# Reordering the opening and the first chunk of the last stage of a three-stage Mamba and feed-forward kernel

**Profiler page.** One profiled execution on the slowest core, in us unless ns is written; L12 is line 12 of the kernel. 1 busy time (PEld: TensorE's weight loads), 2 busy tenths in 40 slices (PEclk: granted clock), 3 DMA queues, 4 the chain that ended last, 5 costly groups with the idle time before them and its releaser, 6 DMA issues. The chain is left out here.

```text
span 4453.1 us, 48998 instructions
## 1 busy us (share of the span) xinstructions
PE 4166.3 (94%) x14186; PEld 2461.5 (55%) x14186; DVE 3676.1 (83%) x4321; ACT 3171.4 (71%) x5821; POOL 3138.2 (70%) x1550
## 2 busy tenths in 40 slices
PE   2999999995999999999999999999999759999999
PEld 1777777774444444444444444444444238888887
DVE  5888888884899999999999999999999744444443
ACT  1666666664899999999999999999999611211111
POOL 0111111110899999999999999999999767777772
PEclk9999999997999999999999999999999879999999
DMA  5566566666576576656665766576656445555550
GB/s 187 190 203 207 186 208 212 214 205 196 152 191 189 155 184 185 184 155 186 187 181 156 193 186 172 158 197 188 168 168 181 142 157 162 169 163 175 176 166 30
DMA packets 581176, 786.71 MB, mean 177 GB/s; under 512 B 102800, under 2 KB 305936, under 8 KB 579368
## 3 DMA queue, kind: packets, MB, share of 16 engines
q1 hardware_dynamic: 570344, 762.57, 58.4%
q10 hardware_dynamic: 10560, 20.97, 1.3%
HBM read 540.17 MB, written 245.18 MB: 176 GB/s over the span
## 5 line engine op out<-in xcount | busy, mean ns | idle before, releaser
L965 POOL TENSOR_TENSOR q<-g,cc 128x1024 f32<-128x1024 f32 x1024 | 2394.6, 2371 | 139.7 <-DVE g L1105 120.6
L1105 DVE TENSOR_TENSOR_SCAN g<-dd,carry,ps_a 128x512 f32<-128x512 f32 x2048 | 2400.3, 1253 | 40.2 <-ACT ps_a L987 24.5
L1045 PE MATMUL ps_y<-q,w_s 128*128 128x512 f32 x4096 | 2098.4, 593 | 24.4 <-POOL q L965 12.7
L987 ACT ACTIVATE ps_a<-dt_s,small 128x512 f32<-128x512 f32 x2048 | 1501.7, 733 | 5.4 <-DVE g L1105 5.4
L976 ACT ACTIVATE dd<-ps_d 128x512 f32<-128x512 f32 x2048 | 1287.7, 629 | 74.7 <-PE ps_d L1032 51.7
L1032 PE MATMUL ps_d<-dm,xk 99*128 99x512 f32 x2048 | 1119.1, 547 | 63.7 <-ACT dd L976 25.9
L1032 PEld LDWEIGHTS ps_d<-dm,xk 99*128 99x128 f32 x2048 | 384.0, 188 | 1223.0 <-ACT dd L976 957.7
L1045 PEld LDWEIGHTS ps_y<-q,w_s 128*128 128x128 f32 x4096 | 778.6, 191 | 184.7 <-issue 59.3
L353 POOL TENSOR_TENSOR xnt_lo<-xnt_f,xnt_hi 128x512 fp32r<-128x512 f32 x64 | 112.5, 1758 | 557.1 <-ACT xnt_hi L378 557.1
L499 PE MATMUL ps_r_f<-xnt_hi,w_hi 128*128 128x512 f32 x1024 | 418.5, 409 | 13.8 <-DVE w_lo L672 13.8
L499 PE MATMUL ps_r_f<-xnt_lo,w_hi 128*128 128x512 f32 x1024 | 402.9, 393 | 0.0
(11 more groups left out here) (162 smaller groups left out, 4439.5 us busy)
## 6 DMA issues: line engine op xcount, KB each, us to landing
w_s<-w_d SPq DMA_DIRECT2D x256, 512.0 KB, 3.8
xk<-xt_d SPq DMA_DIRECT2D x768, 132.0 KB
xt_d<-xt_f SPq DMA_DIRECT2D x256, 256.0 KB, 3.1
cc<-c_d SPq DMA_DIRECT2D x128, 512.0 KB, 11.3
dm<-band_d SPq DMA_DIRECT2D x192, 264.0 KB
xs_d<-xs_f SPq DMA_DIRECT2D x128, 256.0 KB, 2.5
zs_d<-zs_f SPq DMA_DIRECT2D x128, 256.0 KB, 3.0
dt_d<-lg_f SPq DMA_DIRECT2D x32, 1024.0 KB, 6.5
```

The costliest lines, as they stand in the source:

```text
L965: pool.tensor_tensor(q[:, s % QB:s % QB + 2, :], g[:, s % GB:s % GB + 2, :], rows, ALU.mult).then_inc(s_q, 2)
L987: act.activation(ps_a[:, s % AB, :], dt[:, blk % DTB, :], ACT.Exp, scale=small[:, blk % MD, S_A + n:S_A + n + 1]).then_inc(s_a, 1)
L1045: pe.matmul(ps_y[:, blk % 2, :], w[:, half % WB, at:at + P], q[:, s % QB, :], start=(n == 0), stop=(n == NS - 1)).then_inc(s_n, 1)
L1105: dve.tensor_tensor_scan(g[:, s % GB, :], dd[:, m % 2, n, :], ps_a[:, s % AB, :], carry[:, m, n:n + 1], ALU.add, ALU.mult).then_inc(s_g, 1)
```

**Starting point.**

| what | value |
|---|---|
| median of 3 runs | 4456.3 us (4453.71 to 4458.13) |
| profiled execution, its span | 4454.84 us, 4453.1 us |
| PE, DVE, ACT, POOL busy | 94%, 83%, 71%, 70% |
| 0 to 80 us: PE busy | 6.33 of 80 us |
| 20 to 60 us: DMA | 318 and 307 GB/s in the two halves |
| 100 to 125 us: PE busy | 25.00 of 25 us |
| 1060 to 1110 us (first to second stage): PE busy | 10.13 of 50 us |
| 3530 to 3600 us (second to last stage): PE busy | 11.74 of 70 us |
| 3950 to 4453 us: PE busy | 494.27 of 503 us |

**Task.**

```python
xn = layernorm(x) * ln_gamma + ln_beta
x_ssm, z = split(xn @ W_in.T)                       # 1024 channels each
x_ssm = silu(causal_conv(x_ssm, 4 taps))            # per channel
xp = x_ssm @ W_xproj.T;  B, C = xp[..., 1:17], xp[..., 17:33]
dt = softplus(xp @ W_dt.T + b_dt) + 0.001
A = -exp(A_log)
for t:  dA = exp(A * dt_t)
        h = clip(dA * h + (1 - dA) / (A + 1e-8) * B_t * x_t, -10, 10)
        y_t = sum_n(C_t * h) + D_param * x_t
x = x + (y * silu(z)) @ W_out.T
xf = layernorm(x)
s = softmax(xf @ W_gate);  w = top2(s) / sum(top2(s))
x = x + xf @ W_shared.T + routed(w, xf @ W_expert.T) + bias
```

**Change tried.**

`setup` is gone. The first transfer is x; W_in comes in four quarters, each split as it lands, and the small parameters are computed behind that. The zeros of `w_d` and the bands are written from a 132-element tile in the first twelve chunks of `front`, the diagonals by four-byte elements one chunk later, and the fill of the first band and the gathering of boundary rows also move into `front`. The plain transposed x (`xnt`) has one buffer where it had two. `-exp(A_log)` and the clip limits stay in SBUF for the scan. In `ffn`, chunk 0's xs, y and zs come in pairs of channel tiles to places of their own, VectorE subtracts its lower y pair by pair behind ScalarE's upper halves, and TensorE projects the first half of the channels of all four row tiles before the second half. The allocation order of tiles is changed so that large ones start at multiples of 512 bytes in each partition. B's and C's rows come in one transfer of four copies instead of three transfers.

```diff
-                for e in range(2):
-                    for h in range(2):
-                        sp.dma_start(band_d[e, h, 0:1, :], zeros[0:1, :]).then_inc(s_zero, 16)
-                        sp.dma_start(band_d[e, h, 1:CH + 1, :].rearrange("(s p) n -> p s n", p=P),
-                                     bcast(zeros[:, 0:1], [(0, SUB), (1, BAND)])).then_inc(s_zero, 16)
-                for m in range(MD):
-                    sp.wait_ge(s_w, m + 1)
-                    sp.dma_start(w_d[m, :, :], w[:, m % 2, :]).then_inc(s_wo[m % 2], 16)
-                for i in range(2):
-                    sp.wait_ge(s_wo[i], 16 * MD // 2)
-                sp.wait_ge(s_zero, 16 * (6 * BATCH + 8))
...
-                for m in range(MD):
-                    e = m % 2
-                    if m >= 2:
-                        dve.wait_ge(s_wo[e], 16 * (m // 2))
-                    step(dve.tensor_tensor(w[:, e, W_DIAG:W_DIAG + NS * P].rearrange("p (n k) -> p n k", n=NS),
-                                           bcast(ident[:, :], [(0, NS), (1, P)]),
-                                           bcast(inv[:, m, :], [(1, NS), (0, P)]), ALU.mult))
-                    step(dve.tensor_copy(w[0:NS, e, W_INVT:W_INVT + P], ps[:, m, :]))
-                    step(dve.tensor_scalar(w[:, e, W_BIG + S_A:W_BIG + S_A + NS], ea[:, m, :], -1.0, None, ALU.mult))
-                    step(dve.tensor_copy(w[:, e, W_BIG + S_D:W_BIG + S_D + 1], d_par[:, m:m + 1]))
-                    step(dve.tensor_scalar(w[:, e, W_BIG + S_LIM:W_BIG + S_LIM + NS], an[:, m, :], 10.0, None, ALU.mult))
-                    dve.sem_inc(s_w, 1)
...
+        xnt = sb("xnt_f", [P, CH], c=c)
...
+        raw_win = [t[:, h * XHALF:(h + 1) * XHALF, :].rearrange("p m t -> p (m t)") for t in (v, lg) for h in range(2)]
...
+        def plain(ch, q):
+
+            return conv[:, 0, :] if ch == 0 and q % 2 else xnt[:, :]
...
+                def clear_band(i):
+
+                    e, h = i // 2, i % 2
+                    sp.dma_start(band_d[e, h, 0:1, :].rearrange("o (j n) -> o j n", n=ZEROS),
+                                 bcast(zeros[0:1, 0:1], [(0, BAND // ZEROS), (1, ZEROS)])).then_inc(s_zero, 16)
+                    sp.dma_start(band_d[e, h, 1:CH + 1, :].rearrange("(p s) n -> p (s n)", p=P).rearrange("p (j n) -> p j n", n=ZEROS),
+                                 bcast(zeros[:, 0:1], [(0, SUB * BAND // ZEROS), (1, ZEROS)])).then_inc(s_zero, 16)
+
+                def clear_diagonal(m, h):
+
+                    sp.dma_start(w_d[m, :, bass.ts(h, NS * P // 2)].rearrange("p (n k) -> p n k", k=P),
+                                 bcast(zeros[:, 0:1], [(0, NS // 2), (1, P)])).then_inc(s_zero, 16)
+
+                def fill_diagonal(m):
+
+                    whole = w_d[m, :, :]
+                    sp.dma_start(bass.AP(tensor=whole.tensor, offset=whole.offset, ap=[(W_PITCH + 1, P), (P, NS)]), inv[:, m, :],
+                                 allow_slow_non_contiguous=True).then_inc(s_diag, 16)
...
                 load_x(0)
-                for stage, at in ((v, 0), (lg, KD // 2)):
-                    sp.dma_start(stage[:, :, :].rearrange("p m t -> p (m t)").rearrange("p (k n) -> p k n", n=2 * DI),
-                                 t_in["W_inT"][at * P:(at + KD // 2) * P, :].rearrange("(k p) n -> p k n", p=P))\
-                        .then_inc(s_wt, 16)
+                for dst, src in ((a_log, t_in["A_log"].rearrange("(m p) n -> p m n", p=P)),
+                                 (gamma[:, :], t_in["ln_gamma"]), (beta[:, :], t_in["ln_beta"])):
+                    sp.dma_start(dst, src).then_inc(s_gb, 16)
+                for k in range(KD):
+                    sp.dma_start(raw_win[k], t_in["W_inT"][k * P:(k + 1) * P, :]).then_inc(s_wq[k], 16)
+                for dst, src in ((taps[:, :, :], t_in["conv_w"].rearrange("(m p) k -> p m k", p=P)),
+                                 (cbias[:, :], t_in["conv_b"]),
+                                 (bdt[:, :], t_in["b_dt"])):
+                    sp.dma_start(dst, src).then_inc(s_wt, 16)
                 for r in range(3):
                     sp.dma_start(raw_dt[r * NX:(r + 1) * NX, :], t_in["W_dtT"]).then_inc(s_wt, 16)
                     sp.dma_start(w_xp[:, :, r * NX:(r + 1) * NX], t_in["W_xprojT"].rearrange("(k p) n -> p k n", p=P))\
                         .then_inc(s_wt, 16)
-                for dst, src in ((gamma[:, :], t_in["ln_gamma"]),
-                                 (beta[:, :], t_in["ln_beta"]),
-                                 (taps[:, :, :], t_in["conv_w"].rearrange("(m p) k -> p m k", p=P)),
-                                 (cbias[:, :], t_in["conv_b"]),
-                                 (bdt[:, :], t_in["b_dt"])):
-                    sp.dma_start(dst, src).then_inc(s_wt, 16)
-                sp.wait_ge(s_lo, 3)
+                load_x(1)
+                sp.wait_ge(s_pool, 1)
+                clear_edges()
+                sp.wait_ge(s_lo, KD + 1)
...
+                    if 0 < ch <= MD:
+                        sp.wait_ge(s_zero, 16 * (EDGES + 2 * ch))
+                        fill_diagonal(ch - 1)
+                    if ch == MD + 4:
+                        sp.wait_ge(s_bto, 32)
+                        sp.wait_ge(s_zero, 16 * (EDGES + 2 * MD + 8))
+                        fill_first_band()
                     store_zs(ch, 6)
                     store_turned(ch, 6)
                     load_x(ch + 2)
+                    if ch < MD:
+                        clear_diagonal(ch, 0)
+                    elif ch < MD + 4:
+                        clear_band(ch - MD)
                     store_zs(ch, 7)
                     store_turned(ch, 7)
+                    if ch < MD:
+                        clear_diagonal(ch, 1)
...
+                for b in range(BATCH):
+                    gather_ahead(b)
+                sp.wait_ge(s_diag, 16 * (4 + MD + 2 + BATCH))
...
-                        if ch * KD + q >= 2:
-                            act.wait_ge(s_xl, ch * KD + q - 1)
-                        for dst in (xnt[:, q % 2, :], xnt_hi[:, ch % 2, q, :]):
+                        if ch > 0:
+                            act.wait_ge(s_xl, ch * KD + q)
+                        elif q >= 2:
+                            act.wait_ge(s_xl, q - 1)
+                        for dst in (plain(ch, q), xnt_hi[:, ch % 2, q, :]):
...
+                def upper_win(k):
+
+                    act.wait_ge(s_wq[k], 16)
+                    act.activation(w_hi[:, k, :], raw_win[k], ACT.Copy).then_inc(s_hi, 1)
+
+                act.wait_ge(s_gb, 48)
+                act.activation(ea, a_log, ACT.Exp).then_inc(s_ea, 1)
+                upper_win(0)
+                scale_xnt(0, 0)
+                scale_xnt(0, 1)
+                upper_win(1)
+                scale_xnt(0, 2)
+                scale_xnt(0, 3)
+                upper_win(2)
+                upper_win(3)
+                act.wait_ge(s_wt, 9 * 16)
...
+                            if ch == 0:
+                                pe.wait_ge(s_lo, q + 1)
...
+                def lower_win(k):
+
+                    dve.wait_ge(s_hi, k + 1)
+                    dve.tensor_tensor(w_lo[:, k, :], raw_win[k], w_hi[:, k, :].bitcast(F32), ALU.subtract).then_inc(s_lo, 1)
...
-                fill_band(0)
-                sp.dma_start(small[:, :, :], w_d[:, :, W_BIG:W_COLS].rearrange("m p s -> p m s"),
-                             allow_slow_non_contiguous=True).then_inc(s_sm, 16)
                 load_x(0, 0)
-                sp.wait_ge(s_band, 32)
...
+        xs0 = [xs[:, m, :] if m < XRING else y_lo[:, m, :].bitcast(F32) for m in range(MD)]
+        xs0_pairs = [xs[:, 0:2, :], xs[:, 2:4, :], y_lo[:, 4:6, :].bitcast(F32), y_lo[:, 6:8, :].bitcast(F32)]
+        zs0_pairs = [t[:, k:k + 2, :, :].rearrange("p k s t -> p k (s t)").bitcast(F32) for t in (t_hi, t_lo) for k in (0, 2)]
...
+                def load_pair(j):
+
+                    at, t = slice(2 * j, 2 * j + 2), bass.ds(1, CH)
+                    for dst, src in ((xs0_pairs[j], xs_d[0, at, :, t]), (y[:, at, :], y_d[0, at, :, bass.ts(0, CH)]),
+                                     (zs0_pairs[j], zs_d[0, at, :, bass.ts(0, CH)])):
+                        sp.dma_start(dst, src.rearrange("m p t -> p m t")).then_inc(s_y[j], 16)
+
+                def load_weights(i, name, r0):
+
+                    sp.dma_start(parts[i][0], t_in[name][r0:r0 + HALF * P, :].rearrange("(k p) n -> p k n", p=P))\
+                        .then_inc(s_wt[i], 16)
+
                 load_rows(0)
+                sp.dma_start(raw_inv, invt_d).then_inc(s_wt[0], 16)
                 sp.dma_start(d_par[:, :], t_in["D_param"]).then_inc(s_dp, 16)
-                load_first(0)
-                load_y(0)
+                load_pair(0)
+                load_pair(1)
+                load_weights(1, "W_outT", 0)
+                load_pair(2)
+                load_pair(3)
+                load_weights(2, "W_outT", HALF * P)
                 load_x(0)
```

(119 more changed lines are left out.)

258 lines of the change are left out of this document (91 added, 167 removed).

**Effect.** Faster: a run takes 2.3% less time than it did.

The changed kernel takes 4353.56 us (median of 4 runs, 4352.36 to 4355.76) against 4457.22 us of the kernel before on the same chip. The ratio is 0.9769, with a 95% interval of 0.9757 to 0.9781: 103.7 us faster. The two profiled executions are 4454.84 and 4355.76 us long, with spans of 4453.1 and 4353.9 us.

| stretch (us) | before | after | difference |
|---|---|---|---|
| start to first convolution (VectorE) | 99.89 | 33.58 | -66.3 |
| from there to the start of the last group of TensorE's projections in the first stage | 952.6 | 962.4 | +9.8 |
| from there to ScalarE's last copy of y in the scan | 2478.5 | 2469.9 | -8.6 |
| from there to the end | 922.1 | 888.0 | -34.1 |

What follows compares the result with a forecast made beforehand. TensorE was taken to pace the first and last stages, the vector engines the scan between, so earlier starts are gained in full if nothing inside grows: 4456 - 62 - 4 - 28 + 5 = 4367 us, range 4345 to 4395.

Steps and rivals of the forecast that it cites:

- The opening: Start to first projection: x goes out at about 1 us instead of 48.75 and the chain shrinks; 62 us gained.
- the first projection itself: First matmul work of the first stage: expected at about 31 us against 93.83 us before.
- Stalls of the first stage: First stage: zeros and 16384 four-byte diagonal writes share the stores' queue, plain xnt has one buffer; 5 us lost.
- The scan's start: Between first stage and scan: band fill moves into the first stage, boundary-row gathering joins its end; 4 us net gain.
- The last stage: Its first chunk: pairs loaded directly and split as they come, half the rows projected first; 28 us gained.
- The loss: Last stage's first chunk: a few of the 32 us earlier start lost in waits for the second half, leaving 28.
- Tile addresses: Changed tile addresses in SBUF: taken as neutral, no time in the sum.
- The way in which the time was said to end on the other side: First 12 chunks' zs stores held 8 us each, scan's GpSimd products 1% slower: 120 us back, about 4480; slower 0.02.

**Why the prediction was right, and which of its terms were not.**

The forecast of 4367 us in a range of 4345 to 4395 us holds the measured 4353.6 us. It rested on four terms and on the view that TensorE or the vector engines fill the stages, so that an earlier start is kept. That view was right: the two profiled spans, 4453.1 and 4353.9 us, differ by 99.2 us, and the main cause, 66.3 us of it, is that the first convolution starts at 33.58 us instead of 99.89 us, because x is asked for at 0.74 us instead of 48.75 us and the chain behind it is shorter. The reverse was tried: a kernel in which x landed 34.5 us later took 40.0 us more.

- The opening, forecast at 62 us: 66.3 us measured at the first convolution. x landed 48.3 us earlier, and the chain from there took 27.2 us instead of 45.2 us. That the order of x and the zeros is behind the larger part of this was tried by itself: with all zeros put ahead of x again, in pieces of kilobytes, x landed 34.5 us later, and the kernel took 4393.6 us. The other 13.8 us of x's earlier landing belong to what else stood ahead of x and went away with it (the staging of weights through VectorE, and the waits that closed that block); they were not taken apart. Of the 18.0 us of the chain, 10.0 us are the wait of the first transpose of x for all weights and small parameters, which is gone. The term that was mis-sized is the first projection itself, forecast at 31 us: it starts at 21.7 us, since each quarter of W_in lets it go, but then it waits for the later quarters, 3.2 us at once, and only the convolution tells when the stage is under way.
- Stalls of the first stage, forecast at 5 us: 9.8 us measured. Three causes had been named: the zeros, the four-byte diagonal writes, and the single buffer for the plain transposed x. The zeros are not the main part of it: with all of them taken out of the stage, its stretch between the second and the last norm was still 848.0 and 851.9 us, against 850.9 us with them and 841.6 us before. Six more runs with zeros inside the stage gave 849.4 to 858.3 us (and one with all tiles shifted by 64 bytes 860.1 us), so what the zeros cost there is within that spread. TensorE waited 8 us more for VectorE. Whether the diagonal writes, the single buffer or the changed order of the tiles does it was not tried, and the cause stays open.
- The scan's start, forecast at 4 us of gain: 8.6 us between the last projection of the first stage and the scan's last copy, and not where it was looked for. The step of the prediction that failed is here. It took the move of the band fill (3.94 us) as kept whole, and so gave the gathering of the boundary rows no price where it went to; and it did not see that gathering as a wait where it came from. The first scan instruction came 1.4 us later behind the first stage, not 4 us earlier, since the closing wait for the gathering costs more than the band fill saved. But the scan lost a wait: before, the sync queue stood for that gathering in the midst of the first loads, and GpSimd waited 12.3 us for c's rows. With the gathering alone put back, the first scan instruction came 30.9 us behind the last group of projections (34.2 us before the change, 35.5 us after it), so what moved out of the scan's start had saved 3.3 us and the gathering cost 4.6 us. In the same run this wait was 12.2 us again, the scan took 2417.6 us from first to last product instead of 2405.8 us, and the kernel 4359.5 us.
- The last stage, forecast at 28 us: 34.1 us. The mechanism was put down as loading y directly in pairs, splitting it in pairs on the way and projecting half of the channels first, 32 us for the first output projection of which 4 us would be lost again. The splitting and the order are 14.1 us of it: with one copy, GpSimd's subtractions and whole row tiles, but with the new loads, the stage took 902.1 us against 888.0 us, and 922.1 us before. Of the other 20.0 us, 12.1 us lie ahead of the first output projection (52.5 us behind the scan's last copy in that run, 64.6 us before), where the new loads let VectorE start on y 14.8 us behind that copy instead of 25.9 us. About 8 us lie between the first and the last output projection (790.8 us in that run, 798.6 us before), where the matmuls that read y took 389 ns instead of 396 ns; no term had these. The loss was undersized as well: with whole row tiles alone put back, the first output projection came 12.3 us later, but the stage was only 3.7 us longer, so some 8.6 us of the early start are lost. That the 8 us which no term had made up for this was luck. The order of the halves and the engine that subtracts do little by themselves: with GpSimd doing the subtractions pair by pair the kernel took 4354.8 us, and with whole row tiles 4357.4 us. What is left of the 14.1 us, about 10 us, is the work in pairs; this is a difference, not a run of its own.
- Tile addresses, taken as neutral: so they were for the scan against the addresses before, since with the gathering put back it took 2417.6 us, and 2415.8 us before. But this was luck rather than insight. A shift by 64 bytes took the kernel to 4414.0 us, one by 256 bytes left it at 4356.9 us.

The sum of the profiled spans is 66.3 - 9.8 + 8.6 + 34.1 = 99.2 us; the medians differ by 103.7 us. The four terms were forecast as 62 - 5 + 4 + 28 = 89 us, so three were too low by 4 to 6 us each, and the stalls were too low by 5 us the other way. The way in which the time was said to end on the other side, stores held back by the diagonal writes by 8 us in each of twelve chunks and slower GpSimd products, did not come: the first stage lost 9.8 us in all inside, and the products took 2374 ns against 2371 ns.

**What to carry to other kernels.**

Where the first input stands behind housekeeping in a queue, the time from the start to its landing is the first thing to read, and its order is cheap to change; but moved housekeeping has to be priced in the pieces in which it is written. With the zeros ahead of x in pieces of kilobytes, x landed 34.5 us later than in the changed kernel, with those in pieces of 512 and 528 bytes 87.5 us later; inside the first stage the small pieces cost nothing that stands out of the spread. A wait in the queue that issues loads is to be looked for in the engines that use those loads later, not at the line where it stands. After any change to the list of tiles, test one shift of all addresses: it costs one line, and here 64 bytes took back 60 of the 104 us that the change had gained.

**What the runs showed of the hardware.**

Where in SBUF a tile starts matters to the transfers: 64 bytes past a multiple of 512 the kernel took 4414.0 us, at 0 and 256 bytes 4353.6 and 4356.9 us. In the scan, TensorE's waits for the rows of x rose from 5.3 to 41.6 us, and the queue's share of the DMA engines between 1200 and 3300 us from 64.5% to 66.7%, with slightly fewer bytes moved. The Trainium skill's page "DMA: Bandwidth & Descriptors", section "How a descriptor splits into AXI transactions", says that a piece that does not begin at a multiple of 256 bytes fetches from the multiple below and pays for the unused bytes. The difference between the two shifts agrees with that. It does not cost time everywhere: with a shift of 32 bytes in the last stage alone, that stage took 887.7 us against 888.0 us.

Zeros written to DRAM in pieces of 512 and 528 bytes moved at 142 GB/s (20 to 60 us of the run with all of them ahead of x), those in pieces of kilobytes at 404 GB/s (20 to 40 us of the other such run, with x's own transfer at the end of it). Most of the small pieces started at addresses in DRAM that are no multiples of 512, as the rows of their tensors are 8836 and 2112 bytes apart; how much of the loss is the size and how much the address was not tried. The Trainium skill's page "DMA: Bandwidth & Descriptors", section "Specifications", gives 512 bytes as the least for the full rate; here pieces of that size moved at about a third of the rate of the long ones, so for pieces placed like these the measurement decides.

The matmul's pace has a small cause that is not found: a median of 396 ns in the output projections before, 389 ns in every kernel since, while matmuls of the same stage that read another activation took 389 ns before as well. The first stage's projections show it too, with 392 ns before and 389 ns after. Shifts of the tiles by 32, 64 and 256 bytes past a multiple of 512 did not bring the slower pace back.
